# Slot tiles without padding in the expert passes of a macaron block

## What was changed

The slots of the experts follow one another without padding, so that a pass has NT = 16 tiles of slots. A tile can hold slots of several experts: the work on TensorE, ScalarE and VectorE goes over NS = 23 pairs of tile and expert, pair i with expert e being of tile i - e. The gate of a token stands only in the pair of its own expert and is zero in the others; VectorE adds y times the gate to the tile's row of x, pair after pair. That is done in all four passes, so each gathers 1 KB rows (the two fp16 parts and x in fp32), and each has slot_gates on TensorE and pair_gates and slot_sums on VectorE. The loads of y and the combine are gone: passes 0 and 1 scatter the new x and load it, passes 2 and 3 scatter to the output. All 16 gathers of a pass are issued together, then its scatters; a scatter waits until pair i + 7 is copied. The bias b2 comes in as a matmul of three fp16 parts. The transposed tiles of a pass are all kept.

```diff
-NS = (TOK - E) // P + E
+NT = TOK // P
+NS = NT + E - 1
...
-RING = 16
-AHEAD = 6
-AHEAD_1 = 12
+RING = NT
...
-    ("logits", 0), ("gate", 0), ("rank", 0), ("inverse", 0),
+    ("logits", 0), ("gate", 0), ("rank", 0), ("inverse", 0), ("slot_gates", 0),
     ("tiles", 0, 0, 11), ("norm", 1, 0), ("tiles", 0, 11, 12), ("norm", 1, 1), ("tiles", 0, 12, 13),
     ("norm", 1, 2), ("tiles", 0, 13, 14), ("norm", 1, 3), ("tiles", 0, 14, 16),
-    ("logits", 1), ("tiles", 0, 16, 18), ("rank", 1), ("tiles", 0, 18, NS), ("inverse", 1),
-    ("tiles", 1, 0, 6), ("columns", 0, 0), ("columns", 0, 1), ("gate", 1),
+    ("logits", 1), ("tiles", 0, 16, 18), ("gate", 1), ("rank", 1), ("tiles", 0, 18, 21), ("inverse", 1),
+    ("slot_gates", 1), ("tiles", 0, 21, NS),
+    ("tiles", 1, 0, 6), ("columns", 0, 0), ("columns", 0, 1),
...
+        in_pf = step_pf[:].rearrange("p t r j b -> p (t r j b)")[:, 0:NT * 2 * D]
+        in_m = step_m[:].rearrange("p t r j b -> p (t r j b)")
+        rows_of = [in_m.rearrange("p (n c) -> p n c", c=2 * D), fetched[:], fetched[:],
+                   in_pf.rearrange("p (n c) -> p n c", c=2 * D)]
...
+        def pairs_to(i):
+            return min(i + E, NS)
...
             def store_rows(p):
                 for g in range(G4):
                     sp.wait_ge(high_ready[p], g + 1)
                     sp.wait_ge(low_ready[p], g + 1)
-                    parts = xhl[p % H][:, 4 * g:4 * g + 4, :, :].rearrange("p n s d -> p n (s d)")
...
+                    parts = xhl[p % H][:, 4 * g:4 * g + 4, :, :].rearrange("p n s d -> p n (s d)").bitcast(F32)
+                    sp.dma_start(of_groups(x_rows[p][:, 0:D], g), parts).then_inc(x_stored[p], 16)
+            def store_x(p):
+                for g in range(G4):
+                    if p < H:
+                        sp.wait_ge(x_loaded[p][g], 16)
+                    else:
+                        n = use_of[("post", p % H, g)]
+                        sp.wait_ge(shared_drained[n % 2], n // 2 + 1)
+                    sp.dma_start(of_groups(x_rows[p][:, D:], g), x[p % H][:, 4 * g:4 * g + 4, :])\
+                      .then_inc(x_put[p], 16)
             def load_y(p):
-                sp.wait_ge(y_scattered[p], 16 * NS)
+                sp.wait_ge(x_put[p], 16 * G4)
+                sp.wait_ge(y_scattered[p], 16 * NT)
                 for g in range(G4):
-                    sp.dma_start(y_tok[p % H][:, 4 * g:4 * g + 4, :],
-                                 y_rows[p % H][0:TOK].rearrange("(n p) d -> p n d", p=P)[:, 4 * g:4 * g + 4, :])\
+                    sp.dma_start(x[p][:, 4 * g:4 * g + 4, :], of_groups(new_rows[p], g))\
                       .then_inc(y_loaded[p][g], 16)
-
...
             store_rows(0)
+            sp.wait_ge(b2_split, 1)
+            for k in range(B_PARTS):
+                sp.dma_start(b2[k:k + 1, :].rearrange("o (p c) -> o p c", p=P), b2_parts[:, k, :])\
+                  .then_inc(b2_placed, 16)
+            store_x(1)
             store_rows(1)
             load_y(0)
             load_y(1)
+            store_x(2)
             store_rows(2)
-            store_last_x()
+            store_x(3)
             store_rows(3)
-            load_y(2)
...
+            for p in (PASSES - 2, PASSES - 1):
+                sp.wait_ge(y_scattered[p], 16 * NT)
...
             def gather(p, i):
                 if i == 0:
-                    pool.wait_ge(rows_ready[p], 1)
+                    if p == PASSES - 1:
+                        pool.wait_ge(rows_ready, 1)
+                    else:
+                        n = use_of[("inverse", p)]
+                        pool.wait_ge(shared_drained[n % 2], n // 2 + 1)
                     pool.wait_ge(x_stored[p], 16 * G4)
-                    if p == PASSES - 1:
...
+                    pool.wait_ge(x_put[p], 16 * G4)
+                    if p == 2:
+                        pool.wait_ge(y_scattered[1], 16 * NT)
+                if p:
+                    pool.wait_ge(xT_ready[p - 1], i + 1)
                 pool.indirect_dma_start(
-                    out=to[:, i, :], out_offset=None, in_=rows,
+                    out=rows_of[p][:, i, :], out_offset=None, in_=x_rows[p],
                     in_offset=bass.IndirectOffsetOnAxis(ap=from_row[p][:, i:i + 1], axis=0))\
-                    .then_inc(done, 16)
+                    .then_inc(fetch(p, i)[0], 16)
             def scatter(p, i):
-                pool.wait_ge(y_copied[p], i + 1)
...
+                pool.wait_ge(y_copied[p], pairs_to(i))
+                to, rows = (out.rearrange("h n p d -> (h n p) d"), to_row) if p == PASSES - 1 else (
+                    (out[0].rearrange("n p d -> (n p) d") if p == 2 else new_rows[p]), from_row[p])
                 pool.indirect_dma_start(
-                    out=y_rows[p % H], out_offset=bass.IndirectOffsetOnAxis(ap=to_row[p][:, i:i + 1], axis=0),
...
+                    out=to, out_offset=bass.IndirectOffsetOnAxis(ap=rows[:, i:i + 1], axis=0),
+                    in_=rows_of[p][:, i, D:2 * D], in_offset=None).then_inc(y_scattered[p], 16)
+            def gathers(p):
+                for i in range(NT):
                     gather(p, i)
-            def there_and_back(p, ahead):
...
+            def scatters(p, lo, hi):
+                for i in range(lo, hi):
                     scatter(p, i)
-                    yield i
...
+            for p in range(2):
+                gathers(p)
+                scatters(p, 0, NT)
+            gathers(2)
+            scatters(2, 0, LAST_BEFORE)
+            gathers(3)
+            scatters(2, LAST_BEFORE, NT)
+            scatters(3, 0, NT)
...
-            def slot_gates():
...
+            def slot_gates(p):
+                pe.wait_ge(gates_in_pairs[p], 1)
+                bank = fill(("slot_gates", p))
                 for n in range(NB):
                     ins = pe.matmul(bank[:, 0:GATE_PARTS * NS], in_lane[:, n, :],
-                                    gate_in_tile[:, n, :, :].rearrange("p k i -> p (k i)"), start=(n == 0),
+                                    gate_in_pair[:, n, :, :].rearrange("p k i -> p (k i)"), start=(n == 0),
                                     stop=(n == NB - 1))
                 ins.then_inc(shared_filled, 1)
...
+                    columns = xT[:].rearrange("p n c -> p (n c)")
+                    x_high = columns[:, bass.ds(e * (-2 * P) + i * 2 * P, P)]
+                    x_low = columns[:, bass.ds(e * (-2 * P) + (i * 2 + 1) * P, P)]
                     flat = w1[:].rearrange("p e s f -> p (e s f)")
                     for c in range(FC):
                         o = h_ps[i % 2][:, c * P:(c + 1) * P]
                         high = flat[:, bass.ds(e * (2 * F) + c * P, P)]
                         low = flat[:, bass.ds(e * (2 * F) + F + c * P, P)]
-                        pe.matmul(o, high, xT[i % 2][:, 0:P], start=True, stop=False)
-                        pe.matmul(o, high, xT[i % 2][:, P:2 * P], start=False, stop=False)
-                        ins = pe.matmul(o, low, xT[i % 2][:, 0:P], start=False, stop=True)
+                        pe.matmul(o, high, x_high, start=True, stop=False)
+                        pe.matmul(o, high, x_low, start=False, stop=False)
+                        ins = pe.matmul(o, low, x_high, start=False, stop=True)
...
+                    pe.matmul(y_ps[i % 2][:, 0:D], b2_scale[:], b2[:, bass.ds(e * D, D)], start=True, stop=False)
                     pe.wait_ge(gelu_done[p], (i + 1) * FC)
                     flat = w2[:].rearrange("p e c d -> p (e c d)")
                     for c in range(FC):
                         ins = pe.matmul(y_ps[i % 2][:, 0:D], hT[i % 2][:, c * P:(c + 1) * P],
-                                        flat[:, bass.ds(e * F + c * D, D)], start=(c == 0), stop=(c == FC - 1))
+                                        flat[:, bass.ds(e * F + c * D, D)], start=False, stop=(c == FC - 1))
                     ins.then_inc(y_ready[p], 1)
...
                     act.wait_ge(xT_ready[p], i + 1)
-                    if i >= 2:
-                        act.wait_ge(h_ready[p], i - 1)
-                    act.activation(xT[i % 2][:], xT_ps[i % 2][:, 0:2 * P], ACT.Copy).then_inc(xT_copied[p], 1)
+                    if p:
+                        act.wait_ge(h_ready[p - 1], pairs_to(i))
+                    act.activation(xT[:, i, :], xT_ps[i % 2][:, 0:2 * P], ACT.Copy).then_inc(xT_copied[p], 1)
...
-                yield from link(dve.tensor_scalar(over[:], counts, P - 1.0, None, ALU.add))
...
+                yield from link(dve.tensor_tensor_scan(ends[:, 0, :], ones8[:], counts, 0.0, ALU.mult, ALU.add))
+                yield from link(dve.tensor_tensor(base[:, :, 0], ends[:, 0, :], counts, ALU.subtract))
...
-                yield from link(dve.tensor_tensor(passed[:], ends[0:1].broadcast_to([1, NS, E]),
...
+                yield from link(dve.tensor_scalar(last_slot[:], ends[:, 0, :], 1.0, -1.0, ALU.max, ALU.add))
```

(150 more changed lines are left out.)

186 lines of the change are left out of this document (54 added, 132 removed).

## The computation

```python
# u (16, 256, 128); experts E = 8, F = 512; M = 64; float32
    def _L0_attn_ref(u, W_omega, b_omega, W_zeta, b_zeta, W_B, b_B, C, D_mat):
        DT = 0.01
        OMEGA_MAX = 100.0
        B, T, D = u.shape
        M = W_omega.shape[0]
        omega = jax.nn.softplus(jnp.einsum('btd,md->btm', u, W_omega) + b_omega)
        omega = jnp.clip(omega, 0.0001, OMEGA_MAX)
        zeta = jax.nn.sigmoid(jnp.einsum('btd,md->btm', u, W_zeta) + b_zeta)
        A = omega * omega
        S = 1.0 / (1.0 + DT * DT * A)
        d = 1.0 - zeta
        F = jnp.einsum('btd,nd->btn', u, W_B) + b_B

        def step(x, inp):
            A_t, S_t, d_t, F_t = inp
            z = x[:, :M]
            y = x[:, M:]
            z_new = d_t * (S_t * z - DT * A_t * S_t * y)
            y_new = d_t * (DT * S_t * z + S_t * y)
            x_new = jnp.concatenate([z_new, y_new], axis=-1) + F_t
            return (x_new, x_new)
        x0 = jnp.zeros((B, 2 * M), dtype=u.dtype)
        tm = lambda a: jnp.swapaxes(a, 0, 1)
        _, xs = jax.lax.scan(step, x0, (tm(A), tm(S), tm(d), tm(F)))
        xs = jnp.swapaxes(xs, 0, 1)
        y = jnp.einsum('btn,dn->btd', xs, C) + jnp.einsum('bte,de->btd', u, D_mat)
        return y

    def _L0_ffn_ref(x, W1, b1, W2, b2, Wr, br):
        b, s, d = x.shape
        e = Wr.shape[1]
        logits = x @ Wr + br
        idx = jnp.argmax(logits, axis=-1)
        probs = jax.nn.softmax(logits, axis=-1)
        gates = jnp.take_along_axis(probs, idx[..., None], axis=-1)[..., 0]
        xf = x.reshape(-1, d)
        idxf = idx.reshape(-1)
        gf = gates.reshape(-1)
        out = jnp.zeros_like(xf)
        for ei in range(e):
            h = jax.nn.gelu(xf @ W1[ei] + b1[ei], approximate=False)
            y = h @ W2[ei] + b2[ei]
            mask = (idxf == ei).astype(xf.dtype)
            out = out + y * (gf * mask)[:, None]
        return out.reshape(b, s, d)

    x = L0_attn_u
    x = x + 0.5 * _L0_ffn_ref(_layernorm(x, axis=-1), L0_ffn_W1, L0_ffn_b1, L0_ffn_W2, L0_ffn_b2, L0_ffn_Wr, L0_ffn_br)
    x = x + _L0_attn_ref(_layernorm(x, axis=-1), L0_attn_W_omega, L0_attn_b_omega, L0_attn_W_zeta, L0_attn_b_zeta, L0_attn_W_B, L0_attn_b_B, L0_attn_C, L0_attn_D_mat)
    x = x + 0.5 * _L0_ffn_ref(_layernorm(x, axis=-1), L0_ffn_W1, L0_ffn_b1, L0_ffn_W2, L0_ffn_b2, L0_ffn_Wr, L0_ffn_br)
    return x
```

## Baseline

| | us |
|---|---|
| median of three runs | 427.92 |
| the three runs | 426.1, 427.92, 811.05 |
| the profiled execution | 424.57 |
| its span | 422.8 |

### One profiled run, no edit

The page is one execution under the profiler, slowest core; times in us unless marked ns, Lnnn a source line. Parts: engine busy times, 40 slices in busy tenths (PEclk is TensorE's granted clock), DMA queues, the critical chain, the costliest instruction groups (busy, mean ns, idle before and its releaser), DMA issues.

```text
span 422.8 us, 9448 instructions
## 1 busy us (share of the span) xinstructions
PE 292.1 (69%) x2552; PEld 239.1 (57%) x2552; DVE 284.7 (67%) x1405; ACT 214.8 (51%) x609; POOL 192.5 (46%) x209
## 2 busy tenths in 40 slices
PE   0822987992967879951595387189997768987940
PEld 0722976991842679720233372158877667986830
DVE  5676682164777997899889988998539683336210
ACT  1740863570568867413650555045646854765720
POOL 2005777777771275530000000077774117777772
PEclk9999996998779999985587559569999979999985
DMA  6941215223320021130000030012124303255310
GB/s 224 422 145 24 54 53 142 50 55 113 82 50 20 12 50 45 40 106 0 0 1 0 2 99 1 0 45 59 51 52 138 107 8 104 81 173 157 81 37 0
DMA packets 27904, 30.46 MB, mean 72 GB/s; under 512 B 4414, under 2 KB 23104, under 8 KB 27600
## 3 DMA queue, kind: packets, MB, share of 16 engines
q1 hardware_dynamic: 21600, 16.74, 12.1%
q0 software_dynamic: 6256, 13.12, 12.1%
HBM read 17.98 MB, written 12.32 MB: 72 GB/s over the span
## 4 chain that ended last, share of the span: by engine, by line
DVE 38%; PE 32%; issue 8%; ACT 7%; DMA 7%; POOL 5%; DVEq 1%; ACTq 1%; POOLq 0%; SPq 0%
PE y_ps L604 11%; DVE state L1216 6%; DVE step_pf L1212 5%; PE h_ps L590 3%; DMA xs<-x_rows,from_row 3%; DVE stats L881 3%; PE h_ps L592 3%; PE h_ps L591 3%; PE h_ps L524 3%; DVE x L1125 3%; DMA step_pf<-last_rows,from_row 3%; ACT xn L706 3%; PE shared L506 2%; PE shared L652 2%; DVE in_lane L1035 2%
## 5 line engine op out<-in xcount | busy, mean ns | idle before, releaser
L431 POOL DMA_INDIRECT xs<-x_rows,from_row x69 | 69.5, 1007 | 136.2 <-DVE from_row L1054 115.8
L759 ACT ACTIVATE hT<-h_ps,b 128x128 f32<-128x128 f32 x368 | 105.1, 368 | 50.7 <-PE h_ps L592 48.4
L604 PE MATMUL y_ps<-w,hT 128*128 x736 | 107.5, 291 | 7.4 <-ACT hT L759 3.5
L604 PEld LDWEIGHTS y_ps<-w,hT 128*128 128x128 f32 x736 | 92.5, 197 | 12.5 <-issue 10.3
L447 POOL DMA_INDIRECT y_rows<-xs,to_row x69 | 69.2, 1003 | 56.3 <-DVE xs L1116 37.6
L590 PE MATMUL h_ps<-xT,w 128*128 128x128 f16 x368 | 73.4, 229 | 7.4 <-ACT xT L749 6.7
L592 PE MATMUL h_ps<-xT,w 128*128 128x128 f16 x368 | 73.3, 228 | 0.0
L591 PE MATMUL h_ps<-xT,w 128*128 128x128 f16 x368 | 72.9, 227 | 0.0
L506 PE MATMUL shared<-ident,xn 128*128 128x128 f32 x96 | 22.6, 381 | 46.7 <-ACT xn L706 43.7
L749 ACT ACTIVATE xT<-xT_ps 128x256 f16<-128x256 f16 x92 | 35.8, 391 | 36.2 <-PE xT_ps L577 35.7
L1216 DVE TENSOR_REDUCE state<-step_pf 128x16 f32<-128x48 f32 x256 | 51.2, 200 | 3.6
(11 more groups left out here) (122 smaller groups left out, 462.2 us busy)
## 6 DMA issues: line engine op xcount, KB each, us to landing
x_rows<-xhl SPq DMA_DIRECT2D x12, 256.0 KB, 3.2
xhl<-y_rows SPq DMA_DIRECT2D x12, 256.0 KB, 3.7
x<-x_in SPq DMA_DIRECT2D x8, 256.0 KB, 7.7
step_pf<-w_in SPq DMA_DIRECT2D x1, 2048.0 KB, 9.9
w<-w_in SPq DMA_DIRECT2D x1, 2048.0 KB, 15.5
xs<-x_rows,from_row POOLq DMA_INDIRECT x69, 3.2
y_rows<-xs,to_row POOLq DMA_INDIRECT x69, 2.3
last_rows<-x SPq DMA_DIRECT2D x4, 256.0 KB, 2.9
```

The lines of the kernel that those rows point to most:

```text
L431: pool.indirect_dma_start(out=to[:, i, :], out_offset=None, in_=rows, in_offset=bass.IndirectOffsetOnAxis(ap=from_row[p][:, i:i + 1], axis ...
L604: ins = pe.matmul(y_ps[i % 2][:, 0:D], hT[i % 2][:, c * P:(c + 1) * P], flat[:, bass.ds(e * F + c * D, D)], start=(c == 0), stop=(c == FC ...
L759: act.activation(hT[i % 2][:, c * P:(c + 1) * P], h_ps[i % 2][:, c * P:(c + 1) * P], ACT.Gelu, bias=b1[:, bass.ds(e * FC + c, 1)], scale=1 ...
```

## Expected

The prediction took GpSimd to bound the four expert passes and VectorE the scan between them. From 427 us it took 15 us at the end and a net 8 us ahead of the scan, giving 404 us, range 394 to 418.

## On the chip

Change in run time: +2.7%.

The kernel after takes 438.11 us (median of 4 runs, 436.82 to 438.21), the kernel before in the same session 427.01 us. The ratio is 1.027 (95% interval 1.022 to 1.031): slower by 2.7%. One of the four runs of the kernel before took 811.05 us; the ratio leaves it out. The prediction was 404 us. The profiled execution has a span of 436.1 us, against 422.8.

What follows compares the result with a forecast made beforehand.

Steps and rivals of the forecast that it cites:

- eats what the 7 missing transposes give: TensorE, every pair: the 3-row bias matmul, about 0.07 us per pair, was to cancel the saving from 7 fewer transposes.
- 4 us, in both early passes, partly hidden: Early passes: TensorE waits for slot gates before its first tile, four products of 0.53 us and ten small instructions, 4 us.
- the other side: Slower case: gates ahead of tiles, chained copies, held scatters cost 5 us a pass, scan another 5; 429 us; over 2% slower 0.04.
- 8 us gained ahead of the recurrence: Before the scan: gather stalls, scatter backlog and combines removed, less the wait for slot gates, net 8 us gained.
- The gather stalls put at 6 us: First pass: the waits on gathers were to vanish, gaining about 6 us.
- The scatter backlog put at 4 us: First pass: the queue of scatters on GpSimd was to vanish, gaining about 4 us.
- The 16 combines that were removed: VectorE before the scan: losing these 16 combines was to gain about 4 us.
- in the scan the combines removed and the gates added cancel: Scan between the passes, bound by VectorE: work removed and work added were to balance, with no net change in time.
- the tail, 15 us: End of last pass: last copy about 9 us earlier (407 to 398), its scatter at once, not 6 us late: 15 us gained.
- GpSimd would have 32 instructions a pass: Each pass: 16 slot tiles give GpSimd 32 instructions, 42 us, instead of 46, about 60 us; TensorE runs its pairs back to back.

## Afterwards

### Why the prediction was wrong

**The main cause.** The change makes a pair of tile and expert dearer for TensorE than a tile was, and puts one new stall ahead of the recurrence. A tile took 1.73 us when nothing held TensorE; a pair takes 2.03 us. That costs 15 us: with the bias matmul left out and the columns of x read from a fixed place the kernel fell from 438.1 to 422.9 us, and a pair took 1.73 us again. The gates of pass 1, for which TensorE waits 5.5 us with two pairs of pass 0 undone, cost 8.5 us more: made after those pairs, the kernel took 429.6 us. With all three taken away (bias matmul, address, stall) it took 414.3 us, against 427 for the kernel before.

**Step that failed: the bias matmul "eats what the 7 missing transposes give".** It was put at 0.07 us a pair, like its neighbours. It has 3 rows, they have 128, and TensorE keeps 0.15 us on either side of it where it keeps 0.055 us between matmuls of one shape. In the kernel as changed these two pauses set the 2.03 us of a pair. Left out, a pair took 1.90 us and the kernel 429.8 us, 8 us less; with the same matmul padded with zeros to 128 rows a pair took 1.93 us and the kernel 430.4 us. The Trainium skill, page "TensorEngine Tiling (Array Packing)", section "Tiling Modes", states that switching the tiling mode drains the engine; the pauses here agree with that if 3 rows count as another mode, which no run here shows by itself.

**Step that was missing: the address of the tile.** Before, a pair's x stood in one of two fixed buffers. Now the tile is i - e, and TensorE's instruction stream must work out its address by register operations. The prediction counted matmuls and no register operations. The kernel before has 12 of them a tile, the kernel after 14 and an ALU operation, one each 0.125 us. With 12 they keep up with the matmuls, at 1.73 us. In the kernel as changed they still run ahead, as the matmul of 3 rows is slower: the first one for the fp32 products starts 0.37 us ahead of its weight load. They are the next limit under it: with the bias matmul gone that lead is 0.095 us, the load comes 0.23 us behind the last fp16 product instead of 0.055, and a pair took 1.90 us. With the fixed place in addition it took 1.73 us, and the kernel 7 us less. The 8 and the 7 us hold in this order; what the fixed place gives with the matmul of 3 rows kept was not run.

**Step that failed: the gates of the slots, "4 us, in both early passes, partly hidden".** VectorE's time for them was about right, 4.1 us from 97.86 us to 101.94 us. Wrong was what they hold up. Both engines have a fixed order, and in it the gates of pass 1 stand before the last pairs of pass 0. TensorE idles 5.54 us; the granted clock is 0.51 (1.2 GHz) for the pairs after the stall; the last scatter of pass 0, and behind it the first gather of pass 1, come late. The gather goes at 112.5 us, at 103.5 us with the gates later. The prediction named this way for the other side (gates in TensorE's order ahead of tiles), at 5 us a pass and 429 us in all; for an outcome slower by over 2% it had a chance of 0.04. It was 8.5 of the 24 us that the three costs make.

**Step that failed: 8 us gained ahead of the recurrence.** Even with the three costs taken away, the recurrence begins at 134.9 us, against 134.7 us. The prediction took all four passes as bound by GpSimd. Pass 0 was not: between its first and its last output product TensorE was busy for 91% of the time, before the change already. Busy time of TensorE (the second number, with its matmuls) and of GpSimd (the sixth) in that stretch, before and with the three costs taken away:

```profile
43.00:96.00 53.00, 48.30 (x527) 45.91 (x524) 28.99 (x123) 33.77 (x115) 40.00 (x39) 0.94 0.27 70
46.00:97.00 51.00, 48.31 (x529) 46.92 (x528) 31.63 (x129) 34.23 (x111) 23.80 (x24) 0.93 0.23 67
```

GpSimd's time falls by 16 us and the stretch by 2, for beside the 23 tiles TensorE has the products of pass 1's normalisation and choice in its order. The gather stalls put at 6 us were 3.7 us (0.98 and 2.72). The scatter backlog put at 4 us was about 1: the last copy of pass 0 ended at 97.6 us and its scatter went at 98.8. And 2.8 us go to the gates of pass 0, for which TensorE waits before its first tile (first output product at 46.4 us instead of 43.6). So the first gather of pass 1 goes at 100.1 us in both kernels. The 16 combines that were removed had taken VectorE 5.0 us, but its busy time from 99 to 124 us is 16.2 us instead of 16.6, as the gates of pass 1 now fall there. In both kernels it also waits 3.0 us for the first output product of pass 1, whose copy stands in its order ahead of the steps of the normalisation. VectorE's waits for output products in that stretch, with the three costs taken away (us in all, times, the longest):

```profile
DVE fetched L1100 <- PE y_ps L590: 4.5, 4, 3.0
```

All this was read from the traces; no run isolates the share of each in the 8 us.

**Step that failed: "in the scan the combines removed and the gates added cancel".** The recurrence itself takes as long (173.9 us against 173.3, with the three costs taken away). But the gates of pass 2 stand in TensorE's order ahead of a group of the recurrence's output products and of the pass's first tile. That group goes 4 us later (277.74 us instead of 273.48), and from the end of the recurrence to the choice of pass 3 it takes 34.5 us instead of 30.6. This is the same mistake as in pass 1, read from the traces; no run moves these gates.

**Step that held: the tail, 15 us.** With the three costs taken away the stretch from the choice of pass 3 to the end took 70.4 us against 84.2, so 14 us. In the kernel as changed it took 75.4 us: the slower pairs ate five of them (71.5 us with the bias matmul left out and the fixed place). That GpSimd would have 32 instructions a pass and be out of the way held too: its busy time fell from 192.5 to 130.9 us.

**The range.** The time of a pair was taken as unchanged, though it counts for some 70 pairs on the path (a rough count along the chain); 0.3 us on each of them would be 21 us, and 15 us were measured. With the 8.5 us of the stall, the 8 us ahead of the recurrence that did not come and the 4 us behind it, the 404 us become 439.5, against 438.1 measured. The range of 394 to 418 us had no room for the pair and the stall alone, which make 427.5 us.

### What to carry to other kernels

Where a change takes work from one engine and lets another run back to back, price the period of that second engine again, in the new form: matmuls by shape, and register operations in its instruction stream by number. Here, with the bias matmul on 128 rows or gone, the matmul was worth 0.03 us a pair and the address worked out at run time 0.17 us. The 3-row matmul had hidden the address: of two such costs in one stretch the slower may hide the other until it is removed. And where each engine runs in a fixed order, look for what the new work stands in front of: the gates of one pass cost 8.5 us more ahead of two leftover pairs than behind them. And before gains are added up, look whether the engine that is relieved was the busiest one in each stage.

### What the runs showed of the hardware

- TensorE's stream had one register operation each 0.125 us within a pair, of 46 ns each by the records. At 12 a pair they were hidden (1.73 us a pair), at 13 and an ALU operation they weren't (1.90 us). At 14 and an ALU operation they were hidden again under a pair of 2.03 us that a matmul of 3 rows held up (lead of 0.37 us).
- A matmul of 3 rows between matmuls of 128 rows started 0.15 us behind the one before and 0.15 us ahead of the next; with 128 rows the matmul in its place was followed at 0.13 us, where the next load stood right behind its register operation (0.095 us), and a pair was 0.10 us shorter.
- After 5.54 us in which TensorE did nothing and the gate matmul of 1.1 us, 24 fp16 products ran 0.105 us apart instead of 0.055 us, at a granted clock of 0.51.
